# Scan of a gated state-space layer: two within-chunk results at a time, and the sixth projection's taps between the last two results

## The diff under test

In a pass TensorE makes the results within chunks 0 and 1 one behind the other, and those of chunks 2 and 3, each pair behind the `off` products it goes with; before, each of the four stood between two projections. The third state moves ahead of the first result. The list of banks follows the new order. VectorE handles the taps of projections 3 and 4 ahead of the third result, and those of the sixth projection (number 5) between the third and the last result; before, they came behind the last. ScalarE's `falls` each move behind the next `square`, the last of them behind `ghi`.

```diff
--- before.py
+++ after.py
@@ -1981,9 +1981,7 @@
     sb, sem = ph.sb, ph.sem
     Q = Banks(ph, "proj", [("p", c) for c in range(PROJ)], 4)
     scan = [("Bt", 0), ("scores", 0)] + [("xt", n) for n in range(NT)]
-    scan += [("U", 0), ("U", 1), ("y", 0), ("U", 2)]
-    for n in range(1, NT):
-        scan += [("off", n), ("y", n)]
+    scan += [("U", 0), ("U", 1), ("U", 2), ("off", 1), ("y", 0), ("y", 1), ("off", 2), ("off", 3), ("y", 2), ("y", 3)]
     scan += [("ss", 0), None, None] + [("o", n) for n in range(NT)]
     B = Banks(ph, "scan", scan, 4)
 
@@ -2282,23 +2280,23 @@
                     last_tap(i + 1, 0)
                     last_tap(i + 1, 1)
                     last_tap(i + 1, 2)
-                    falls(i + 1, 0)
                 square(0)
                 if more:
+                    falls(i + 1, 0)
                     last_tap(i + 1, 3)
-                    falls(i + 1, 1)
                 square(1)
                 if more:
+                    falls(i + 1, 1)
                     last_tap(i + 1, 4)
-                    falls(i + 1, 2)
+                    last_tap(i + 1, 5)
                 square(2)
                 if more:
-                    last_tap(i + 1, 5)
-                    falls(i + 1, 3)
+                    falls(i + 1, 2)
                 square(3)
                 for c in range(GC):
                     act.activation(ghi[:, c, :], y[:, c, :], ACT.Copy, scale=nvec[:, c:c + 1]).then_inc(s_ghi, 1)
                 if more:
+                    falls(i + 1, 3)
                     gates(i + 1, 0)
                     gates(i + 1, 1)
                     activated(i + 1, 0)
@@ -2453,22 +2451,21 @@
                 state(1)
                 if more:
                     convolve(i + 1, 0, own)
+                state(2)
                 weighted(2)
-                state(2)
                 if more:
                     convolve(i + 1, 1, own)
                 result(0)
+                result(1)
                 weighted(3)
-                result(1)
                 if more:
                     convolve(i + 1, 2, own)
+                    convolve(i + 1, 3, own)
+                    convolve(i + 1, 4, own)
                 result(2)
                 if more:
-                    convolve(i + 1, 3, own)
-                    convolve(i + 1, 4, own)
+                    convolve(i + 1, 5, own)
                 result(3)
-                if more:
-                    convolve(i + 1, 5, own)
                 for c in range(GC):
                     dve.wait_ge(s_ghi, GC * i + c + 1)
                     dve.scalar_tensor_tensor(out=glo[:, c, :], in0=y[:, c, :], scalar=nvec[:, c:c + 1],
@@ -2594,19 +2591,18 @@
                 state(1)
                 if more:
                     project(i + 1, 1)
-                within(0)
                 state(2)
                 if more:
                     project(i + 1, 2)
                 off(1)
+                within(0)
                 within(1)
                 if more:
                     project(i + 1, 3)
+                    project(i + 1, 4)
                 off(2)
+                off(3)
                 within(2)
-                if more:
-                    project(i + 1, 4)
-                off(3)
                 within(3)
                 if more:
                     project(i + 1, 5)
```

## The computation

```python
proj = einsum('bld,pd->blp', hidden, W_in)          # gate, x, B, C (512 wide model, 8 groups of 8 heads)
hbc  = silu(conv1d(hbc, 4 taps) + conv_b)           # x, B, C
scores = C_c @ B_c^T                                # per chunk
Y_diag = (scores * Lmat) @ xdt                      # result within the chunk
states = B_c^T @ (decay_states * xdt)               # new state of the chunk
Y_off  = (C_c @ prev_state) * state_decay           # what the earlier chunks add
g  = (Y_diag + Y_off + D * x) * silu(gate)
gg = g * rsqrt(mean(g * g over the group) + EPS)
out = (gg * norm_weight) @ W_out^T
```

## Baseline

| | |
|---|---|
| Time, median of 3 runs | 5308.56 us (5308.15 to 5321.32) |
| Time of the profiled execution, its span | 5318.79 us, 5317.2 us |
| Busy: TensorE matmul, weight load | 4920.9 us (93%), 4141.4 us (78%) |
| Busy: VectorE, ScalarE, GpSimd | 3689.3 us (69%), 2716.8 us (51%), 1364.7 us (26%) |
| Mean traffic to and from HBM | 198 GB/s |

### Profiler output for the unedited kernel

How to read it: one execution, slowest core, us unless ns; L and a number is a source line. 1 busy time by engine, 2 the same in 40 slices (tenths; PEclk the granted TensorE clock), 3 DMA queues, 4 the chain that set the end, 5 groups by cost and what they waited for, 6 DMA issues and landing times. The chain is left out here.

```text
span 5317.2 us, 90241 instructions
## 1 busy us (share of the span) xinstructions
PE 4920.9 (93%) x29800; PEld 4141.4 (78%) x29800; DVE 3689.3 (69%) x4831; ACT 2716.8 (51%) x4241; POOL 1364.7 (26%) x1342
## 2 busy tenths in 40 slices
PE   7899976999999999489999999999995999999998
PEld 3565456999888888377878778888874999999987
DVE  3666565887777788467777777777774666666688
ACT  1111213555544477366666666666652555555576
POOL 1222023777677611011111111111120111111011
PEclk9998987999999999599999999999996999999999
DMA  1000025999988897465666575666534766676697
GB/s 71 24 0 24 16 75 224 307 306 299 299 287 292 268 309 249 150 226 187 198 217 197 187 225 188 196 206 210 189 110 169 222 197 198 198 205 199 196 316 266
DMA packets 353404, 1051.01 MB, mean 198 GB/s; under 512 B 36944, under 2 KB 88528, under 8 KB 351600
## 3 DMA queue, kind: packets, MB, share of 16 engines
q1 hardware_dynamic: 306272, 905.33, 51.3%
q0 software_dynamic: 47056, 144.73, 9.4%
HBM read 933.26 MB, written 121.11 MB: 198 GB/s over the span
## 5 line engine op out<-in xcount | busy, mean ns | idle before, releaser
L1503 DVE TENSOR_TENSOR experts_a_wlo<-experts_a_raw,experts_a_whi 128x1024 fp32r<-128x1024 f32 x483 | 703.9, 1464 | 140.8 <-ACT experts_a_whi L1457 125.6
L1503 DVE TENSOR_TENSOR experts_b_wlo<-experts_b_raw,experts_b_whi 128x1024 fp32r<-128x1024 f32 x483 | 588.4, 1225 | 199.3 <-ACT experts_b_whi L1457 181.7
L1457 ACT ACTIVATE experts_a_whi<-experts_a_raw 128x1024 fp32r<-128x1024 f32 x483 | 510.4, 1057 | 207.9 <-PE experts_a_down_bank L1580 114.7
L1457 ACT ACTIVATE experts_b_whi<-experts_b_raw 128x1024 fp32r<-128x1024 f32 x483 | 510.2, 1057 | 207.4 <-PE experts_b_down_bank L1580 114.8
L2512 PE MATMUL groups_proj_bank<-groups_hhi,groups_wp 128*128 128x512 f32 x1280 | 542.7, 424 | 30.7 <-DMA groups_hlo<-turned_x 17.9
L1578 PE MATMUL experts_a_up_bank<-experts_a_xhi,experts_a_whi 128*128 128x256 f32 x1792 | 508.9, 284 | 3.7 <-DVE experts_a_wlo L1503 3.3
L1578 PE MATMUL experts_b_up_bank<-experts_b_xhi,experts_b_whi 128*128 128x256 f32 x1792 | 508.0, 283 | 3.0 <-DVE experts_b_wlo L1503 3.0
L1579 PE MATMUL experts_b_up_bank<-experts_b_xlo,experts_b_whi 128*128 128x256 f32 x1792 | 507.9, 283 | 0.0
L1580 PE MATMUL experts_b_up_bank<-experts_b_xhi,experts_b_wlo 128*128 128x256 f32 x1792 | 507.9, 283 | 0.0
L1579 PE MATMUL experts_a_up_bank<-experts_a_xlo,experts_a_whi 128*128 128x256 f32 x1792 | 507.8, 283 | 0.0
L1580 PE MATMUL experts_a_up_bank<-experts_a_xhi,experts_a_wlo 128*128 128x256 f32 x1792 | 507.8, 283 | 0.0
(11 more groups left out here) (466 smaller groups left out, 11789.5 us busy)
## 6 DMA issues: line engine op xcount, KB each, us to landing
experts_a_raw<-in_experts SPq DMA_DIRECT2D x483, 512.0 KB, 5.3
experts_b_raw<-in_experts SPq DMA_DIRECT2D x483, 512.0 KB, 4.4
groups_wp<-wsplit SPq DMA_DIRECT2D x320, 512.0 KB, 4.4
wsplit<-experts_a_wtwo POOLq DMA_DIRECT2D x132, 512.0 KB, 5.2
groups_L<-cum_rows SPq DMA_DIRECT2D x128, 512.0 KB, 4.6
groups_wo<-wsplit SPq DMA_DIRECT2D x128, 512.0 KB, 5.3
experts_a_wraw<-in_wall POOLq DMA_DIRECT2D x132, 256.0 KB, 6.1
groups_rising<-rise_rows SPq DMA_DIRECT2D x192, 128.0 KB, 3.9
```

Of the source, the lines that this page charges most:

```text
L1457: act.activation(whi[r][:, :], raw[c][:, :], ACT.Copy).then_inc(s_hi[r], 1)
L1503: return dve.tensor_tensor(out=out, in0=whole, in1=hi.bitcast(F32), op=ALU.subtract)
```

## Measured

The kernel now needs 0.96% more time.

The changed kernel takes 5364.39 us (5362.67 to 5366.45), beside 5312.05 us for the kernel before on the same chip: a ratio of 1.0096, 95% interval 1.0079 to 1.0114, some 52 us. The forecast was 5325 us with a range up to 5342; the direction was right, the size a third of what came.

The account below looks back on a forecast made before the run. TensorE was taken to set the pace of the 32 passes before. A 0.4 us later output projection and 0.1 to 0.2 us on VectorE's chain made 0.5 us a pass, 16 us in all: 5325 us, between 5286 and 5342.

Parts of the forecast that it names:

- TensorE's wait for the taps, ahead of the tenth projection, goes away: In each pass, TensorE's 0.39 us of idle time for the taps of the sixth projection was to vanish.
- The pairs save a few tenths of a microsecond of TensorE's time: Where TensorE changes between tile widths, the change was to save perhaps a few tenths of a microsecond.
- The output projection starts 0.4 us later: Last result 2.2 us later; square, ghi and last glo follow, starting the output projection near 3033.4 instead of 3033.04.
- ScalarE's later copy of the transposed B: Copy near 3047 instead of 3044.70; TensorE waits over 1 us at the third transposed chunk, VectorE's chain may gain 0.1-0.2 us.
- The sum: 0.5 us a pass, 16 us in all: Late output projection and VectorE's longer chain together: 0.5 us in each of 32 passes, 16 us, giving 5325 us.
- The way to the other side: VectorE reaches the last result a microsecond earlier; 32 passes give back some 25 us: 5284 us; over 0.3% faster, chance 0.2.

## Looking back

### Why the prediction was right in direction and wrong in size

The main cause of the measured 52 us: VectorE adds the taps of the sixth projection ahead of the last result instead of behind it. The last result, its square, its rounded part ghi and the last remainder glo come later, TensorE runs out of work just ahead of the output projection, and in about half the passes that idle time also costs it half its clock for the first matmuls behind it. With this swap alone made in the kernel before, the time was 5355.25 us against 5309.55; with the taps alone put back in the changed kernel it was 5320.49 us, and with the swap left in and the idle time filled with matmuls it was 5330.89 us. A pass is counted from its first transpose.

- **TensorE's wait for the taps, ahead of the tenth projection, goes away.** Right. 12.8 us of waiting there in 30 passes became nothing.
- **The pairs save a few tenths of a microsecond of TensorE's time.** Right, and rather more than a few tenths, but it was worth nothing here: the last matmul of the projections starts 39.79 us into a pass that has no wait for a bank (3052.29 less 3012.50), and 40.50 us (3097.73 less 3057.23) with the swap but without the pairs and the moved state. Matmuls in 128-column tiles for what the earlier chunks add start 0.11 us apart, and the first one in a 64-column tile starts 0.20 us after the last of them; a pass had eight changes between the widths and now has four, which as an estimate from these two numbers is 0.4 us of the 0.71. The 0.71 us only lengthen TensorE's wait, since VectorE and ScalarE set when the output projection may start.
- **The output projection starts 0.4 us later, as square, ghi and glo follow the late result with nothing in the gap.** The mechanism was right, the size too small: 43.0 us into a pass against 42.2, 0.8 us. The chain from the last result to the start was taken as square 0.65, ghi 2.5, glo 0.75 and 0.3 us in between, 4.2 us; the trace has 4.4 us from the end of the last result (3050.43 + 0.69 = 3051.12) to 3055.50. Another 0.23 us is a gate multiplication of 0.92 us instead of 0.69, which in the new order falls beside an addition on GpSimd. The Trainium skill, SBUF — State Buffer, "Who interferes with whom", says that a VectorE instruction with two inputs in SBUF contends with a GpSimd instruction that reads SBUF, over a pair of ports that one of them locks; the trace agrees that they contend, as the multiplication that starts at 3034.52, inside GpSimd's addition from 3034.43 to 3034.89, is 0.23 us longer. That is less than the 0.37 us that the addition still had to run, so the trace does not show VectorE held back for all of it.
- **ScalarE's later copy of the transposed B makes TensorE wait over 1 us and delays VectorE by 0.1 to 0.2 us.** Right in the first step, wrong in the rest. The copy comes 2.2 us into the pass (3068.73 less 3066.50) where it came 0.6 us in (3044.70 less 3044.07), but only in the passes behind an output projection at full clock. In these, 15 of the 30, TensorE waits 0.45 to 0.49 us, not over 1 us, and VectorE copies the first state 7.80 us into the pass before and after alike. The wait costs nothing: the output projection starts 43.0 us into the passes that have it and into those that don't.
- **The sum: 0.5 us a pass, 16 us in all.** This is the step that failed, and less by its terms than by what it left out. The late start alone is worth 0.8 us a pass, 23.8 us in 30 passes. It was put at 0.4, and 0.1 for the copy of B that cost nothing made up a part of the difference. The other 28.1 us is TensorE's clock, a term that the prediction put at nothing: it counted idle time as if it cost its own length only. In 16 of 30 passes the output projection took 12.35 to 13.92 us instead of 11.03, with a granted clock of 0.78 to 0.89 where it was 1.00: the first matmuls start 0.43 us apart, the pace of 1.2 GHz, then 0.23 us, that of 2.4 GHz. With five matmuls more in each pass that only fill the idle time, the clock stayed at 1.00, no output projection was slow and the time was 5330.89 us, near the forecast of 5325 and inside its range of 5286 to 5342. It is the clock, then, that took the time out of the range. The Trainium skill, TensorE: Matmul & The Clock Gate, "What's actually happening", has the array at one of two clocks, 1.2 or 2.4 GHz, by how busy it has been; by that rule, the trace agrees in both levels, and the added matmuls, which gave back more than they cost, bear it out.
- **The way to the other side: VectorE a microsecond earlier than put, and 5284 us.** It didn't come about. The last result ended 38.62 us into the pass (3051.12 less 3012.50), where the prediction had it at 3029.2 in a pass that began at 2990.84, which is 38.4: 0.2 us later and not a microsecond sooner.

### What to carry to other kernels

When two pieces of work on a busy engine change places, ask which of them starts a chain across other engines that must end before the next stage. The piece with the long tail goes first, and the one with no tail fills the wait for it; here 2.3 us of taps had stood in just that gap. And count a new idle time of TensorE ahead of a dense run of matmuls at more than its length: here 1.2 to 1.8 us of waiting, and 0.8 us where the swap stood alone, was followed by another 1.3 to 2.9 us lost in about every second pass.

### What was not expected of the hardware

- The length of the idle time does not decide by itself whether the clock falls. With the taps put back behind the last result in the changed kernel, TensorE waited 1.56 us in one piece in the middle of dense projections, and no output projection was slow in 30 passes. With the swap alone, in the kernel before, it ran the small sums of squares (8 matmuls of 2 columns, from 3098.15) and idled 0.82 us up to the start at 3100.02, between dense work, and 15 of 30 were slow. Whether the place of the idle time or the small matmuls beside it make the difference is not shown.
- The clock fell in some passes and not in others that look the same. With the swap alone the output projections nearly alternate between 12.6 and 11.0 us. In the changed kernel two of 11.0 us mostly follow a longer one, with one stretch of six longer ones and one of four. As far as can be seen this is not what makes the times of one kernel spread: those of the changed kernel, with 16 longer output projections in its trace, lie within 4 us, and those of the kernel with the taps put back, with none, within 15 us.
- Five matmuls a pass that compute nothing of use made the kernel 33 us faster.
